# Interaction tower over embedding look-ups: tables side by side in 128 rows, a third wide look-up, and a new placing of work in the rounds

**Profiler page.** The page is one execution under the profiler, slowest core; times in us unless marked ns, Lnnn a source line. Parts: engine busy times, 40 slices in busy tenths (PEclk is TensorE's granted clock), DMA queues, the critical chain, the costliest instruction groups (busy, mean ns, idle before and its releaser), DMA issues.

```text
span 585.9 us, 12077 instructions
## 1 busy us (share of the span) xinstructions
PE 568.2 (97%) x5100; PEld 172.9 (30%) x5100; DVE 533.2 (91%) x551; ACT 315.1 (54%) x222; POOL 398.1 (68%) x421
## 2 busy tenths in 40 slices
PE   2989999999999999999999999999999999999997
PEld 0423323223223233322232333322223233223232
DVE  3999999999999999988999999988999999999972
ACT  4569399999958962159666985149801110000002
POOL 6777777777777777777777777777777777770000
PEclk9999999999999999999999999999999999999999
DMA  5788313122320320300231220200312010200100
GB/s 131 189 227 238 69 32 77 24 51 49 86 50 18 83 51 14 86 13 14 52 87 51 50 50 14 51 15 15 76 24 50 14 49 15 52 14 2 37 1 1
DMA packets 31493, 32.57 MB, mean 56 GB/s; under 512 B 9512, under 2 KB 25352, under 8 KB 31440
## 3 DMA queue, kind: packets, MB, share of 16 engines
q1 hardware_dynamic: 17352, 24.37, 15.5%
q0 software_dynamic: 13312, 6.84, 7.0%
q10 hardware_dynamic: 776, 0.60, 0.5%
HBM read 21.21 MB, written 0.07 MB: 36 GB/s over the span
## 4 chain that ended last, share of the span: by engine, by line
PE 90%; DVE 7%; DMA 1%; issue 1%; ACT 0%; SPq 0%; DVEq 0%
PE t_ps L884 38%; PE h_ps L897 31%; PE misc_ps L868 12%; DVE products L735 5%; PE misc_ps L921 4%; PE misc_ps L951 1%; DMA products<-in_tbl 1%; PE t_ps L921 1%; PE t_ps L868 1%; PE misc_ps L933 0%; PE misc_ps L916 0%; DVE one_hot L712 0%; PE t_ps L904 0%; DVE windows L742 0%; DVE products L697 0%
## 5 line engine op out<-in xcount | busy, mean ns | idle before, releaser
L735 DVE TENSOR_TENSOR products<-t_ps,windows 128x1024 f32<-128x1024 f32 x400 | 467.0, 1214 | 28.0 <-PE t_ps L884 25.3
L534 POOL DMA_INDIRECT x_rows<-in_cold_rows,ids_sb x416 | 397.5, 956 | 126.8 <-issue 126.5
L884 PE MATMUL t_ps<-windows,w_sb 32*128 32x512 f32 x1600 | 264.5, 641 | 1.4 <-DVE products L735 1.4
L897 PE MATMUL h_ps<-products,dw_sb 128*16 128x512 f32 x1600 | 211.0, 599 | 0.4 <-DVE products L735 0.4
L571 ACT ACTIVATE one_hot<-hot_ids_h,vectors_sb 125x2048 bf16<-125x2048 f16 x69 | 137.2, 1988 | 4.7 <-PE misc_ps L868 4.7
L577 ACT ACTIVATE one_hot<-one_hot 125x2048 bf16<-125x2048 bf16 x69 | 131.7, 1909 | 2.5 <-ACT h_sb L610 0.6
L884 PEld LDWEIGHTS t_ps<-windows,w_sb 32*128 32x128 f32 x1600 | 88.6, 183 | 110.2 <-issue 58.8
L868 PE MATMUL misc_ps<-one_hot,hot_parts 125*32 125x512 bf16 x1056 | 77.2, 392 | 4.7 <-DVE hot_parts L702 4.1
L897 PEld LDWEIGHTS h_ps<-products,dw_sb 128*16 128x16 f32 x1600 | 26.2, 94 | 152.8 <-issue 92.2
L868 PEld LDWEIGHTS misc_ps<-one_hot,hot_parts 125*32 125x32 bf16 x1056 | 30.8, 100 | 73.1 <-issue 56.9
L586 ACT ACTIVATE windows<-misc_ps 128x512 f32<-128x512 f32 x13 | 7.7, 593 | 73.6 <-PE misc_ps L868 73.5
(11 more groups left out here) (49 smaller groups left out, 92.4 us busy)
## 6 DMA issues: line engine op xcount, KB each, us to landing
x_rows<-in_cold_rows,ids_sb POOLq DMA_INDIRECT x416
hot_ids_h<-hot_ids_dram SPq DMA_DIRECT2D x11, 512.0 KB
windows<-windows SPq DMA_DIRECT2D x40, 128.0 KB
windows<-windows SPq DMA_DIRECT2D x80, 64.0 KB
products<-in_tbl SPq DMA_DIRECT2D x12, 125.0 KB
w_sb<-in_w_rows SPq DMA_DIRECT2D x1, 896.0 KB
dw_sb<-in_dw SPq DMA_DIRECT2D x4, 216.0 KB, 4.9
w_sb<-in_w_rows SPq DMA_DIRECT2D x1, 832.0 KB, 8.2
```

The lines of the kernel that those rows point to most:

```text
L534: pool.indirect_dma_start(x_rows[:, g - HOT_GROUPS, t, :], None, cold_rows[:, :], bass.IndirectOffsetOnAxis(ap=rows_sb[:, b, g - HOT_GROUP ...
L735: dve.tensor_tensor(products[:, m % RING, :, :], t_ps[:, m % SLOTS, :, :], factor, ALU.mult).then_inc(multiplied, 1)
L884: last = pe.matmul(t_ps[:, m % SLOTS, at, :], w_sb[s * E:(s + 1) * E, i * P:(i + 1) * P], window(b, ROUNDS[i][s][0])[s * E:(s + 1) * E, :] ...
L897: last = pe.matmul(h_ps[QUAD * s:QUAD * s + D, :], dw_sb[:, GROUP * i + s, :], products[:, m % RING, in_slot(b, i, s // 2).index(s), :], s ...
```

**Starting point.**

| what | us |
|---|---|
| median of 3 runs | 587.71 (587.65 to 588.25) |
| the profiled execution | 587.74, span 585.9 |
| busy TensorE | 568.2 |
| busy VectorE | 533.2 |
| busy ScalarE | 315.1 |
| busy GpSimd | 398.1 |
| granted clock of TensorE, mean | 0.997 |

**Task.**

```python
# 2048 samples, 40 fields, tables of 1000, 1250, 12500 or 125000 rows of 32
e = jnp.stack([tbl_0[ids[:, 0]], ..., tbl_39[ids[:, 39]]], axis=1)   # (2048, 40, 32)
xi, xj = e[:, idx_i, :], e[:, idx_j, :]                              # 780 pairs i < j
t = jnp.einsum('bpe,pef->bpf', xi, W)                                # W: (780, 32, 32)
p = jnp.einsum('bpf,bpf->bp', t, xj)
h = p @ dense_w + dense_b                                            # (2048, 16)
z = (h - mean(h)) * rsqrt(var(h) + 1e-3) * gamma + beta
h = relu(concat([z, dense_ctx], axis=1) @ W_top1 + b_top1)           # 32 -> 512
h = relu(h @ W_top2 + b_top2)                                        # 512 -> 256
y = h @ W_top3                                                       # (2048, 1)
```

**Patch.** The tables come packed by group, with 128 partitions instead of 125, in one transfer a group instead of four; the first ids are loaded first, and ids lie by block and group in memory. VectorE converts the first ids and half of the first spread; ScalarE makes the last chunk of each first look-up. The two subtractions that split the wide tables move from VectorE to GpSimd, between the gathers of the second group. Group 5 is looked up in block 3 too, so that 25 groups are gathered. The mixed windows have another layout and are made by four copies instead of six. Look-ups, one-hots, turns and MLP get new rounds; 88 chunks are made by ScalarE (69 before) and 38 by VectorE (47 before).

```diff
-WIDE_BLOCKS = (0, 1)
+WIDE_BLOCKS = (0, 1, 3)
...
-    return [((a, x), (a, b), (a, x), (a, b)), ((b, y), (b, y), (b, b), (a, a))]
+    return [((a, b), (a, x), (a, x), (a, b)), ((b, y), (x, b), (y, y), (a, a))]
...
-ACT_MADE = {(0, WIDE_GROUP): (0, 2, 4, 6, 8), (1, 0): range(7), (1, 1): range(7), (1, 2): range(7),
-            (1, WIDE_GROUP): (0, 1, 2, 3, 4), (2, 0): range(6), (2, 1): (0, 1, 2, 4), (2, 2): range(6),
-            (3, 0): range(6), (3, 1): range(8), (3, 2): range(8)}
...
 BITES = [
-    {0: (0, 2, FIRST_UNITS, PARTS * CHUNKS), **spread_out(0, WIDE_GROUP, 4, (3, 4, 4, 4, 5, 5, 5)),
-     **spread_out(1, 0, 13, (2, 2, 2, 2, 3, 2, 2, 2, 2, 3, 2)), **spread_out(1, 1, 25, (2, 2, 2, 2, 3, 2, 2, 2, 2, 3, 2)),
-     **spread_out(1, 2, 37, (2, 2, 2, 2, 3, 2, 2, 2, 2, 3, 2))},
-    {**spread_out(1, WIDE_GROUP, 0, (4, 4, 4, 4, 4, 4, 3, 3)), **spread_out(2, 0, 8, (3,) * 8),
-     **spread_out(2, 1, 18, (3,) * 8), **spread_out(2, 2, 41, (3,) * 8)},
-    {**spread_out(3, 0, 0, (2, 3, 2, 3, 2, 2, 3, 2, 3, 2)), **spread_out(3, 1, 12, (2,) * 12),
-     **spread_out(3, 2, 39, (2, 3, 2, 3, 2, 2, 3, 2, 3, 2))},
-    {}]
+    {**spread_out(0, 2, {
+         1: 6}, FIRST_UNITS),
+     **spread_out(0, WIDE_GROUP, {
+         4: 6, 5: 6, 6: 6, 7: 6, 8: 1, 9: 5}),
+     **spread_out(1, 0, {
+         11: 1, 13: 1, 15: 2, 16: 3, 17: 5, 18: 2, 19: 2, 21: 5, 23: 3}),
+     **spread_out(1, 1, {
+         24: 5, 25: 1, 26: 1, 27: 1, 28: 1, 29: 3, 30: 3, 31: 2, 32: 1, 33: 5, 34: 1}),
+     **spread_out(1, 2, {
+         36: 1, 37: 1, 38: 5, 39: 2, 40: 1, 41: 1, 42: 2, 43: 1, 44: 1, 45: 2, 46: 1, 47: 1, 48: 5})},
+    {**spread_out(1, WIDE_GROUP, {
+         0: 3, 1: 2, 2: 5, 3: 3, 4: 3, 5: 5, 6: 4, 7: 5}),
+     **spread_out(2, 0, {
+         8: 1, 9: 3, 10: 2, 11: 3, 12: 6, 13: 4, 14: 3, 15: 2}),
+     **spread_out(2, 1, {
+         18: 2, 19: 2, 20: 2, 21: 4, 22: 2, 23: 2, 24: 6, 25: 3, 26: 1}),
+     **spread_out(2, 2, {
+         41: 2, 42: 3, 43: 2, 44: 2, 45: 4, 46: 5, 47: 4, 48: 2})},
+    {**spread_out(3, 0, {
+         0: 1, 1: 2, 2: 1, 3: 2, 4: 3, 5: 4, 6: 3, 7: 2, 8: 2, 9: 1, 10: 1, 11: 2}),
+     **spread_out(3, 1, {
+         14: 5, 15: 1, 16: 4, 17: 2, 18: 5, 19: 3, 20: 2, 21: 2}),
+     **spread_out(3, 2, {
+         37: 3, 38: 2, 39: 1, 40: 1, 41: 2, 42: 3, 43: 1, 44: 1, 45: 2, 46: 2, 47: 4, 48: 2})},
+    {**spread_out(3, WIDE_GROUP, {
+         0: 1, 1: 2, 2: 3, 3: 2, 4: 6, 5: 3, 6: 3, 7: 2, 8: 4, 9: 4})}]
+FIRST_BY_ACT = {(0, k): (CHUNKS - 1,) for k in range(HOT_GROUPS)}
...
 SQUARES = [
-    by_act(0, WIDE_GROUP, (0, 1, 3, 5, 7)) + by_act(1, 0, (9, 10, 11, 13, 14, 16, 17)) +
-    by_act(1, 1, (19, 21, 22, 24, 25, 27, 28)) + by_act(1, 2, (30, 31, 33, 34, 36, 37, 39)) +
-    by_act(1, WIDE_GROUP, (41, 42, 44, 45, 47)),
-    by_act(2, 0, (1, 2, 4, 5, 7, 8)) + by_act(2, 1, (9, 11, 13, 18)) + by_act(2, 2, (30, 31, 33, 34, 36, 38)) +
-    at_rounds(3, 0, (43, 44, 45, 47), range(4)),
-    at_rounds(3, 0, (1, 3), (4, 5)) + by_act(3, 1, (4, 5, 7, 8, 12, 13, 14, 17)) +
-    by_act(3, 2, (28, 30, 31, 33, 34, 36, 38, 40)),
-    []]
+    at_rounds(0, WIDE_GROUP, (0, 0, 3, 3, 5, 5), (1, 2, 6, 7, 8, 9)) +
+    at_rounds(1, 0, (7, 10, 12, 12, 12, 16, 17, 17), (0, 1, 2, 3, 4, 5, 6, 7)) +
+    at_rounds(1, 1, (17, 18, 23, 24, 27), (0, 1, 5, 6, 7)) +
+    at_rounds(1, 2, (27, 30, 31, 31, 36, 37, 39), (0, 2, 3, 4, 5, 6, 7)) +
+    at_rounds(1, WIDE_GROUP, (39, 40, 40, 41, 42), (0, 1, 2, 3, 4)),
+    at_rounds(1, WIDE_GROUP, (0, 0, 0, 1), (5, 6, 7, 9)) + at_rounds(2, 0, (4, 4, 8, 8, 8), (1, 2, 4, 5, 6)) +
+    at_rounds(2, 1, (11, 13, 14, 17, 18, 20, 20), (1, 2, 3, 4, 5, 6, 7)) +
+    at_rounds(2, 2, (26, 27, 30, 35, 37, 38), (0, 1, 2, 5, 6, 7)) + at_rounds(3, 0, (40, 42, 43, 46), (0, 1, 2, 3)),
+    at_rounds(3, 0, (0, 1, 1, 4), (4, 5, 6, 7)) + at_rounds(3, 1, (5, 5, 7, 16, 17, 18, 18), (0, 1, 2, 3, 5, 6, 7)) +
+    at_rounds(3, 2, (22, 26, 26, 33, 34, 37, 37, 37), (0, 1, 2, 3, 4, 5, 6, 7)) +
+    at_rounds(3, WIDE_GROUP, (41, 45, 47, 47), (0, 1, 2, 3)),
+    at_rounds(3, WIDE_GROUP, (2, 2, 4, 4, 7), (4, 6, 7, 8, 9))]
 EQUALS = [
-    by_dve(0, WIDE_GROUP, (3, 4, 5, 7, 8)) + by_dve(1, 0, (18,)) +
-    by_dve(1, 1, (27,)) + by_dve(1, 2, (39,)),
-    by_dve(1, WIDE_GROUP, (1, 2, 3, 4, 5)) + by_dve(2, 0, (11, 12)) + by_dve(2, 1, (17, 19, 20, 21)) +
-    by_dve(2, 2, (43, 45)),
-    by_dve(3, 0, (4, 6)),
-    []]
-
-TURNS_AFTER = [{6: (0, 4), 15: (0, 6), 21: (0, 7), 29: (0, 8), 37: (0, 9), 47: (1, 3)}] + [
-    {i: (b, g) for i, g in {5: 4, 10: 5, 16: 6, 22: 7, 30: 8, 38: 9}.items() if not (g == WIDE_GROUP and b in WIDE_BLOCKS)}
-    for b in range(1, BLOCKS)]
-for b in range(1, BLOCKS - 1):
-    TURNS_AFTER[b][47] = (b + 1, 3)
-WIDE_REST_AFTER, WIDE_MIDDLE_AFTER, WIDE_LOW_AFTER = 0, 1, 2
+    at_rounds(0, WIDE_GROUP, (1, 4, 5, 5), (0, 3, 4, 5)) + at_rounds(1, 1, (18, 20, 24), (2, 3, 4)) +
+    at_rounds(1, 2, (33,), (1,)),
+    at_rounds(1, WIDE_GROUP, (2,), (8,)) + at_rounds(2, 0, (6, 7, 12), (0, 3, 7)) + at_rounds(2, 1, (12,), (0,)) +
+    at_rounds(2, 2, (32, 34), (3, 4)),
+    at_rounds(3, 1, (16,), (4,)),
+    at_rounds(3, WIDE_GROUP, (3,), (5,))]
+ACT_MADE = {**FIRST_BY_ACT, **{(b, k): [c for events in SQUARES for _, (b2, k2, c) in events if (b2, k2) == (b, k)]
+            for events in SQUARES for _, (b, k, _) in events}}
+
+
...
+TURNS_AFTER = [
+    {7: (0, 4), 16: (0, 6), 22: (0, 7), 30: (0, 8), 38: (0, 9), 48: (1, 3)},
+    {4: (1, 4), 14: (1, 6), 21: (1, 7), 28: (1, 8), 38: (1, 9), 46: (2, 3)},
+    {4: (2, 4), 6: (2, 5), 14: (2, 6), 22: (2, 7), 30: (2, 8), 37: (2, 9), 47: (3, 3)},
+    {4: (3, 4), 9: (3, 6), 20: (3, 7), 25: (3, 8), 33: (3, 9)}]
+WIDE_REST_BEFORE, WIDE_LOW_BEFORE = 1, 5
...
             def load_hot_tables(k):
-                n = chunks(k)
-                for f in range(GROUP):
-                    table = wide_tables[f] if k == WIDE_GROUP else hot_tables[GROUP * k + f]
-                    sp.dma_start(stage(k)[:, f * n * E:(f + 1) * n * E], table.rearrange("(p c) e -> p (c e)", c=n)
-                                 ).then_inc(hot_tables_in[table_no(k)], 16)
+                rows = wide_rows if k == WIDE_GROUP else hot_rows[:, k, :]
+                sp.dma_start(stage(k), rows).then_inc(hot_tables_in[table_no(k)], 16)
...
-                sp.dma_start(x[0:2 * E, :], first[0:2 * E, :]).then_inc(done, 16)
-                sp.dma_start(x[2 * E:P, :], second[2 * E:P, :]).then_inc(done, 16)
-                for s in range(GROUP):
-                    rows = slice(s * E, (s + 1) * E)
-                    sp.dma_start(y[rows, :], (second if s % 2 else first)[rows, :]).then_inc(done, 16)
+                sp.dma_start(x[0:2 * E, :], second[2 * E:P, :]).then_inc(done, 16)
+                sp.dma_start(x[2 * E:P, :], first[0:2 * E, :]).then_inc(done, 16)
+                sp.dma_start(y[0:2 * E, :], first[E:3 * E, :]).then_inc(done, 16)
+                sp.dma_start(y[2 * E:P, :], second[E:3 * E, :]).then_inc(done, 16)
...
+            sp.dma_start(first_ids[:, :], hot_ids[0:HOT_GROUPS, :].rearrange("r (f n) -> (r f) n", n=BS)).then_inc(first_ids_in, 16)
             sp.dma_start(selector[:, :, :], select).then_inc(select_in, 16)
+            load_hot_tables(0)
             sp.dma_start(vectors_sb[:, :], vectors).then_inc(vectors_in, 16)
-            load_hot_tables(0)
             load_hot_tables(1)
-            load_weights(0)
             load_hot_tables(2)
             load_hot_tables(WIDE_GROUP)
+            load_weights(0)
...
+            def split_rest(k):
+                pool.wait_ge(high_parts, table_no(k) + 1)
+                pool.tensor_tensor(stage_rows(k), stage_rows(k), table_part(k, 0), ALU.subtract).then_inc(wide_rest_left, 1)
+
+            def split_low(k):
+                pool.wait_ge(middle_parts, table_no(k) + 1)
+                pool.wait_ge(wide_rest_left, 1)
+                pool.tensor_tensor(table_part(k, 2), stage_rows(k), table_part(k, 1), ALU.subtract).then_inc(wide_low_parts, 1)
...
                 for t in range(TURNS):
+                    if (b, g) == (0, HOT_GROUPS + 1) and t == WIDE_REST_BEFORE:
+                        split_rest(WIDE_GROUP)
+                    if (b, g) == (0, HOT_GROUPS + 1) and t == WIDE_LOW_BEFORE:
+                        split_low(WIDE_GROUP)
...
+            store_hot_ids()
+            convert(0)
+            split_high(0)
+            split_high(1)
+            convert(1)
+            split_middle(0)
+            act.wait_ge(vectors_in, 16)
+            square_ids(0, CHUNKS - 1)
+            one_minus_square(0, CHUNKS - 1)
+            split_middle(1)
+            split_high(2)
             act.dma_start(matrices_sb[:, :], matrices).then_inc(matrices_in, 16)
             act.dma_start(ids_sb[:, 2:, :, :], ids[:, 2:, :, :]).then_inc(later_cold_ids_in, 16)
-            prepare_first_ids()
-            convert(0)
-            split_high(0)
-            split_middle(0)
-            split_high(1)
-            convert(1)
-            split_middle(1)
```

(139 more changed lines are left out.)

26 lines of the change are left out of this document (10 added, 16 removed), and 23 rows, old and new, of the table MLP_AFTER.

**Estimate beforehand.** VectorE and TensorE were taken to limit the main loop in turns. Terms of -5 (VectorE relief), -3 (earlier start), +2 (look-up) and +1.5 (late gathers) summed to -4.5 us: 583.0 us, 8 times in 10 between 575 and 589.

**Effect.** The changed kernel takes 592.61 us (median of 20; 588.35 to 593.93) against 587.90 us. It is slower. The groups are told apart by TensorE's mean granted clock: of the 20, those with 0.994 (11) take 592.6 to 593.9 us, and the others 588.4 to 592.1 us. The profiled execution is one of the shorter, 589.63 us with a span of 587.8 us and a clock of 0.997.

What follows compares the result with a forecast made beforehand.

Steps and rivals of the forecast that it cites:

- The rounds start about 3 us earlier: Start: one 128-row table transfer instead of four, and last first-look-up chunks on ScalarE, start the rounds about 3 us earlier.
- 1.5 us for the late gathers: Block 0: GpSimd's two subtractions hold back every gather, so waits for windows lose some early start; 1.5 us charged.
- the estimate of 2 to 3: GpSimd's queue in block 0: each of its two wide subtractions was estimated to take 2 to 3 us.
- Of VectorE's 11 us I count 5: Main loop: about 11 us less VectorE work, counted as 5 us because blocks 1 and 2 are near TensorE's limit.
- 2 us for the third look-up: Last block: 120 more wide look-up matmuls, about 7.8 us of TensorE, where it has little room; 2 us charged.
- The way to the other side: Late block 0 gathers eat the head start and TensorE bounds the last block: about 592 us; slower given 19%.
- The other half: Last block, within the way to about 592 us: it becomes bound by TensorE for the full 7.8 us.

**Why the prediction was wrong.**

The forecast was 583.0 us, 4.5 us faster: two gains of 8 us together (5 for VectorE's relief, 3 for an earlier start) and two costs of 3.5 us (2 for the third wide look-up, 1.5 for GpSimd's subtractions). The kernel took 592.61 us, 4.7 us slower.

**Main cause.** The kernel is slower because two parts of the change cost more than the rest of it brings. The subtractions of the wide tables stand in GpSimd's queue ahead of the gathers of block 0: with only these put back on VectorE the kernel took 589.09 us, against 590.91 us for the changed kernel run beside it (1.8 us by these medians, 3.5 us from the first median of 592.61). The third wide look-up, in the last block, costs 2.7 us: with it undone as well the kernel took 586.38 us. That is 0.34% faster than the kernel before, where the full change is 0.64% slower; the subtractions undone alone leave 589.09 us and the look-up undone alone leaves 588.61 us, both still slower than before.

**Where the forecast went wrong most.** These two costs are 4.5 us together (590.91 to 586.38 us), 1 us over the 3.5 of the forecast. The gains are further off: with both costs undone, what is left of the change brings 1.7 us (588.05 to 586.38), where 8 were forecast. Even with the two costs right it would have been some 6 us too low. That the first median lies another 1.7 us above the second (592.61 and 590.91 us for the same kernel) goes with the share of long executions, 11 of 20 and 4 of 10.

**"The rounds start about 3 us earlier": this step failed.** The first table did arrive 3.7 us earlier (6.49 against 10.22 us), but round 0 began at 37.02 us, not before 34.15. I followed the first table, and the start ends with the third group of ids. ScalarE had taken on six activations of 1.9 to 2.0 us for the last chunks, four of them ahead of those ids, and converted the ids at 25.96 us (25.52 before). With these chunks back on VectorE it did so at 22.25 us, and round 0 began at 32.97 us. A head start was there to be had, and ScalarE's new work took it: with the subtractions and the look-up undone but these chunks left on ScalarE, round 0 began at 34.01 us, as before the change. All three undone together was not run. Then came GpSimd's subtraction: VectorE's four compares took 5.10 instead of 2.85 us, the largest single one 3.1 us, and the 24 matmuls behind them ran at half clock in 2.75 us instead of 1.5.

The Trainium skill, on the page "SBUF — State Buffer", section "Who interferes with whom", says that VectorE and GpSimd share a pair of ports which one instruction holds for its whole length, so that the loser is blocked and not slowed, and that a tensor_scalar can be such an instruction. This case agrees: one compare of some 0.75 us lasted 3,105 ns beside a subtraction of 2.67 us, and with the subtraction elsewhere the four took 2.88 us. In all five traces with the subtraction on GpSimd the long compare ended some 0.56 us after the subtraction did, whether it had begun 0.45 us after it or 0.26 us before it.

**"1.5 us for the late gathers": the mechanism was right and the term mis-sized.** The two subtractions took 2.67 and 2.63 us, inside the estimate of 2 to 3. But I left out two things that come with them: the blocked compares, and what follows a stall. A wait of GpSimd for ScalarE's high part (1.4 us in this trace) is none in a second trace of the same kernel, where the gathers themselves took longer. The last gather of group 4 began at 52.61 instead of 45.30 us; in the two kernels with the subtractions back on VectorE it began at 47.69 and 49.54 us, so that 3 to 5 of the 7.3 us are theirs, and the rest is open. The 16 DMA engines were full at the time (a share of 1.09 from 56 to 60 us), with weights, ids and copies beside the gathers. The rows of this gather landed 6.65 us later in the short trace, where VectorE waited 1.7 us. Rounds 4 to 8 took 15.0 us there, 13.9 with the subtractions back on VectorE and 12.5 before the change: the wait is 1.1 us of the loss. In a long execution (traced with the third look-up removed) they landed 8.84 us later; VectorE waited 5.1 us, and TensorE, idle as long, came back at half clock for some 4 us, so that rounds 4 to 8 took 19.4 us. Executions with a mean clock of 0.994 are 15 of 30 of the changed kernel and none of twenty in the two kernels with the split on VectorE. They are what lifts the median from about 589.5 to 592.6 us. No long execution of the changed kernel itself was traced, so it is inferred that its stall has the same length. In sum the term of 1.5 us measured 1.8 us by the medians beside each other (2.2 us by the means), although VectorE had 3.0 us of subtractions back in that run.

**"Of VectorE's 11 us I count 5": this step failed too.** A gain came only where I had counted least on it: blocks 1 and 2 were 2.9 and 0.7 us shorter, and 2.8 and 0.4 us shorter with both costs undone. But in that kernel block 0 took 141.1 us against 139.9 before, and the last block 122.5 against 121.3, so that 0.9 us of gain were left in the trace. In part the relief was smaller than counted: VectorE's busy time fell by 4.4 us, as it also converts ids now (0.41 and 1.23 us) and one compare grew by 2.3 us. In block 0 a head start is lost in two ways. With the first chunks back on VectorE the rounds began 4.0 us earlier than in the changed kernel and block 0 ended only 1.3 us earlier, VectorE having waited 2.55 us for gathered rows. And with the subtractions back on VectorE, where it does not wait for rows at all, block 0 still took 141.0 us. Rounds 15 to 25 alone took 28.0 us there against 25.7 before; look-up work has new places in these rounds, and whether that costs it, no run tells.

**"2 us for the third look-up": nearly right.** The last block grew from 121.3 to 124.8 us, and shrank to 122.5 without it: 2.3 us in the block and 2.7 in the median, of 8 us of matmuls. The other 1.2 us of the block stay when the look-up goes; whether they come from the new places of the last block's work, no run tells.

**The way to the other side** was named with 592 us: gathers pushed back by the subtractions and a wait for the high part, eating the whole head start. Gathers pushed back, a wait for their rows and no head start did happen, though the head start was lost to ScalarE's new chunks before any row was waited for. The other half, a last block longer by the full 7.8 us, did not; 1.2 us of a longer last block without any look-up, the blocked compares and the half clock stand in its place. That the time of 592 us came out is luck in part, as the sizes behind it are others.

**What to carry to other kernels.**

A queue of gathers that just keeps pace is a critical resource even when its engine is 68% busy: count when the last gather is issued and when its rows are needed before putting anything in front of it, and price the wait of that engine for others too. Work moved from VectorE to GpSimd in SBUF isn't free for VectorE, because a compare beside it was blocked until GpSimd's instruction had ended, while two products beside the second subtraction, which read PSUM and one window, took 2.36 us as ever. A gain in one engine's busy time should be counted in the block where that engine is the limit, and not in the sum. A change made of many parts should be run with its suspects undone one by one and together: here two parts of some 2 us each hid a gain of 1.7 us.

**What the runs showed that was not expected.**

A stall of TensorE can be paid twice. With 5.1 us without work, its granted clock was 0.50 from 64 to 68 us; after the wait of 1.7 us in the changed kernel it stayed at 1.00. And an average hides this: the changed kernel's executions at a mean clock of 0.994 took 592.6 to 593.9 us and most others about 589.5 us. In the one long execution traced, of the kernel without the third look-up, only block 0 was longer than in the short trace of the changed kernel.

The time in which the same gather lands varies: 6.65 us in one kernel's trace and 8.84 us in another's, issued within 0.7 us of the same moment, with the DMA engines full in both. In the kernel before with GpSimd's subtractions, where it was issued at 57.87 us and the DMA share was 0.21 from 58 to 60 us, VectorE turned its rows 2.5 us later. What decides between 6.65 and 8.84 us is not shown.
